# Turning the second softmax's shares with four wide transposes into another PSUM bank, in a decoder layer with routed experts

## The chip, the cores and the metric

The kernel runs on one core of a Trainium2 chip. Its engines are TensorE (PE, with its weight loads as PEld), VectorE (DVE), ScalarE (ACT), GpSimd (POOL) and SyncE (SP, which issues most transfers). The metric is the device time of one execution in microseconds; lower is better.

## The reference, cut to what matters

One decoder layer over 16 sequences of 128 tokens with 256 features: self-attention, a retention-like cross-attention, and a feed-forward stage with a router, shared experts and 8 routed experts. A layer norm follows each. The change lies in the router, which computes, for each of 2048 tokens:

```
scores = jax.nn.softmax(x @ gate_weight.T, axis=-1)
topk_w, topk_idx = jax.lax.top_k(scores, TOPK)                     # 6 of 64
w_dense = jnp.zeros((T, E), x.dtype).at[jnp.arange(T)[:, None], topk_idx].add(topk_w)
flat = w_dense[:, inv_mapping]                                     # (T, 8, 8)
scalar = flat.sum(-1)
soft = jax.nn.softmax(jnp.where(flat == 0, -1000000000.0, flat), axis=-1)
```

`soft` gives each token 8 shares for each of the 8 experts, 64 numbers in all. The experts use it as `x + w @ muW.T` and to weigh their low-rank terms. The shared part is `silu(x @ sh_gate_W.T) * (x @ sh_up_W.T) @ sh_down_W.T`.

## The kernel before, in words

The program has three stages, each a block of its own with a barrier behind it: self-attention (to about 402 us), cross-attention and routing in one block (`cross_and_route`, to about 556 us), and the routed experts. Every engine runs its own list of instructions in the order in which the code writes them; semaphores (`wait_ge`, `then_inc`) tie the engines together. [...] fp32 products are made of three matmuls each (`product`, L48 to L50), on operands split into a high and a low part.

The routing works on 4 chunks (c = 0 to 3) of 512 tokens, `CHUNKS` = 4, `CT` = 512, with `TT` = 4 tiles of 128 tokens each. For each chunk, PE runs these steps, in between those of its neighbours:

- `shared_in(c, k)`, k = 0 to 2: 12 matmuls of 512 columns into a gate and an up bank. ACT takes the silu of the gate bank (`shared`, L1164), DVE multiplies (L1347), ACT copies the product's high part (L1168), POOL subtracts its low part (L811). `shared_out(c)` multiplies by the down weights, two halves of 18 matmuls into the two banks of `y_bank`; DVE adds them to the residual (L1354).
- `logits(c)` (L988) into `token_bank`. DVE (`largest1`, L1366 and L1368), ACT (`exp1`, L1172) and DVE (`choose`, up to L1390) make the first softmax and the kept 6 of 64 scores, `kept`.
- `turn_kept(c)` (L1044): four transposes of `kept`, 64 columns each, into `turned_bank`. ACT (L1182), in the last chunk DVE (L1448), copies it to `keptT`.
- `flat(c)` (L1052): `keptT` times a one-hot matrix, into `token_bank`. ACT's `exp2` (L1178), DVE's `largest2` (L1396, and the mask L1398) and `soften` (up to L1412) make the second softmax `soft2`, 64 columns per tile of tokens. `logits(c + 1)` waits for the mask, since it writes the same bank.
- `soft_out(c)` (L1036): the shares are turned, so that they lie along the partitions. They go in two groups of `GR` = 32 rows. For each group (n = 0, 1) four transposes of 32 columns go into a bank of that group's own: in chunks 0 and 1 the two of `y_bank`, in chunks 2 and 3 a gate and an up bank. So it waits for `share_added` or `inner_ready`, which say that these are free.
- ACT's `soft_high(c)`: for each group three evictions of 32 rows and 512 columns, two to `softT` (L1188) and one to `softT32` (L1191), which SP stores to HBM (L793). DVE's `split_soft(c)`: for each group one subtraction (L1360), which needs ACT's copy and increments `softT_lo`.

The order on PE in the middle of it, for chunk c: `shared_in(c + 1, 0)`, `turn_kept(c)`, `shared_in(c + 1, 1)`, `flat(c)`, `shared_out(c)` with `logits(c + 1)` between its halves, `shared_in(c + 1, 2)`, `soft_out(c)`. At the end: `shared_in(3, 2)`, `logits(3)`, `shared_out(2)`, `soft_out(2)`, the first half of `shared_out(3)`, `turn_kept(3)`, `flat(3)`, the second half, `soft_out(3)`. On ACT `soft_high(c)` comes ahead of the silu of `shared(c + 2, 0)`, and `take_kept(c + 1)` behind that.

Of the kernel before, what the change touches and what calls it, by code (L numbers as in the profile page):

```python
# [6 lines left out]
F32 = mybir.dt.float32  # L7

F32R = mybir.dt.float32r
ACT = mybir.ActivationFunctionType  # L10
AX = mybir.AxisListType

P = 128
# [10 lines left out]
FK = E  # L24
CT = 512
CHUNKS = B * S // CT
TT = CT // P
SI = 3
# [580 lines left out]
GROUPS = 2  # L609
GR = F // GROUPS * F  # L610
# [38 lines left out]
def cross_and_route(nc, a, r, stats, ident, W, ctxT0, held, xT, xT32, Wroute, softT, share_of, soft_dram, stage, scale,  # L649
# [8 lines left out]
    with m.ctx:  # L658
# [33 lines left out]
        soft2 = m.sb("soft2", TT * FK)  # L692
# [4 lines left out]
        bank = [m.bank(f"bank{n}") for n in range(8)]  # L697
        gate_bank, up_bank, y_bank = [bank[0], bank[2]], [bank[1], bank[3]], [bank[4], bank[5]]
        token_bank, turned_bank = bank[6], bank[7]
        soft_bank = lambda c, n: (y_bank if c < CHUNKS - 2 else [(gate_bank, up_bank)[i][c % 2] for i in range(2)])[n]  # L700

        const_in, eps_ready, gram_ready, gram_out = (
            m.sem("const_in"), m.sem("eps_ready"), m.sem("gram_ready"), m.sem("gram_out"))
# [30 lines left out]
        soft_turned, softT32_ready, softT_lo = m.sem("soft_turned"), m.sem("softT32_ready"), m.sem("softT_lo")  # L734
        up_ready, silu_ready, inner_ready, inner_hi, inner_lo = (
            m.sem("up_ready"), m.sem("silu_ready"), m.sem("inner_ready"), m.sem("inner_hi"), m.sem("inner_lo"))
        share_y, share_added = m.sem("share_y"), m.sem("share_added")
# [113 lines left out]
        def _(pe):  # L851
# [9 lines left out]
            for h in range(XH):  # L861
                mm = pe.matmul(bank[4][:, h * HD:(h + 1) * HD], WhT[:, h * HD:(h + 1) * HD], WhT[:, h * HD:(h + 1) * HD],
                               start=True, stop=True)
            mm.then_inc(gram_ready, 1)
            for n in range(4 * CHUNKS):
                c, h = n // 4, n // 2 % 2
# [9 lines left out]
                else:  # L876
                    for b in range(CB):
                        mm = pe.matmul(bank[n % 4][:, b * HD:(b + 1) * HD], ctxT[c][:, h * CT + b * S:h * CT + (b + 1) * S],
                                       Wh[:, h * HD:(h + 1) * HD], start=True, stop=True)
# [129 lines left out]
            def shared_out(c, halves=range(2)):  # L1009
                pe.wait_ge(inner_lo, SI * (c + 1))  # L1010
                for i in halves:
                    if c == 0:
                        pe.wait_ge(turned2_lo, 2 * CHUNKS)
                    elif c < CHUNKS - 1:
                        pe.wait_ge(softT_lo, GROUPS * (c - 1) + i + 1)
                    else:
                        pe.wait_ge(share_added, 2 * (c - 1) + i + 1)
                    if c < CHUNKS - 2 and i:
                        logits(c + 1)
                    for j in range(2):  # L1020
                        t = 2 * i + j
                        for k in range(SI):
                            mm = product(pe, y_bank[i][:, j * D:(j + 1) * D], innerT[c % 2][k][:, t * P:(t + 1) * P],
                                         Wd[:, k * D:(k + 1) * D], first=k == 0, last=k == SI - 1)
                    mm.then_inc(share_y, 1)

            def soft_out(c):
                pe.wait_ge(soft2_ready, c + 1)
                for n in range(GROUPS):
                    if c < CHUNKS - 2:  # L1030
                        pe.wait_ge(share_added, 2 * c + n + 1)
                    else:
                        pe.wait_ge(inner_ready, SI * CHUNKS + c - CHUNKS + 1)
                    for t in range(TT):
                        at = (t * GROUPS + n) * GR
                        mm = pe.transpose(soft_bank(c, n)[0:GR, t * P:(t + 1) * P], soft2[:, at:at + GR], ident[:, :])  # L1036
                    mm.then_inc(soft_turned, 1)

            def turn_kept(c):
                pe.wait_ge(kept_ready, c + 1)  # L1040
                if c == 0:
                    pe.wait_ge(r_ready, 2 * CHUNKS)
                for t in range(TT):
                    mm = pe.transpose(turned_bank[0:E, t * P:(t + 1) * P], kept[:, t * E:(t + 1) * E], ident[:, :])  # L1044
                mm.then_inc(kept_turned, 1)
# [37 lines left out]
        def _(act):  # L1083
# [98 lines left out]
                act.activation(keptT[:, :], turned_bank[0:E, :], ACT.Copy).then_inc(keptT_ready, 1)  # L1182

            def soft_high(c):
                for n in range(GROUPS):
                    act.wait_ge(soft_turned, GROUPS * c + n + 1)
                    for at in (0, 2 * GR):
                        ins = act.activation(softT[n][at:at + GR, c * CT:(c + 1) * CT], soft_bank(c, n)[0:GR, :], ACT.Copy)  # L1188
                    if c:
                        act.wait_ge(soft_stored, 16 * GROUPS * c)  # L1190
                    act.activation(softT32[:, n * CT:(n + 1) * CT], soft_bank(c, n)[0:GR, :], ACT.Copy  # L1191
                                   ).then_inc(softT32_ready, 1)

            for n in (CHUNKS - 1, CHUNKS):
                deviation(n)
# [22 lines left out]
        def _(dve):  # L1218
# [30 lines left out]
            for h in range(XH):  # L1249
                c = slice(h * S, (h + 1) * S)  # L1250
# [98 lines left out]
            def shared_out(c, halves=range(2)):  # L1349
                for i in halves:  # L1350
                    t = c * TT + 2 * i
                    dve.wait_ge(share_y, 2 * c + i + 1)
                    two = r[:, t * D:(t + 2) * D]
                    dve.tensor_tensor(two, y_bank[i][:, :], two, ALU.add).then_inc(share_added, 1)  # L1354

            def split_soft(c):
                for n in range(GROUPS):
                    dve.wait_ge(softT32_ready, GROUPS * c + n + 1)
                    cols = slice(c * CT, (c + 1) * CT)
                    dve.tensor_tensor(softT[n][GR:2 * GR, cols], soft_bank(c, n)[0:GR, :], softT[n][0:GR, cols].bitcast(F32),  # L1360
                                      ALU.subtract).then_inc(softT_lo, 1)

            def largest1(c):
# [37 lines left out]
            def soften(c):  # L1401
                n = c + 1
                dve.wait_ge(masked_ready2, n)
                dve.tensor_reduce(mass2[:, :], e2_8, AX.X, ALU.add).then_inc(mass2_ready, 1)
                dve.wait_ge(mass2_ready, n)
                dve.tensor_scalar(mass2[:, :], mass2[:, :], 0.5, None, ALU.max).then_inc(guard_ready, 1)
                dve.wait_ge(guard_ready, n)
                dve.reciprocal(part2[:, :], mass2[:, :]).then_inc(part2_ready, 1)
                dve.wait_ge(part2_ready, n)
                if c:  # L1410
                    dve.wait_ge(soft_turned, GROUPS * c)
                dve.tensor_tensor(soft2[:, :].rearrange("p (t k) -> p t k", k=F), e2_8, wide(part2, TT * F, F), ALU.mult  # L1412
                                  ).then_inc(soft2_ready, 1)

# [22 lines left out]
            c = CHUNKS - 1  # L1437
# [6 lines left out]
            shared_out(c - 1, (0,))  # L1444
            choose(c)
            shared_out(c - 1, (1,))
            dve.wait_ge(kept_turned, c + 1)
            dve.tensor_copy(keptT[:, :], turned_bank[0:E, :]).then_inc(keptT_ready, 1)  # L1448
            split_soft(c - 1)
            shared_out(c, (0,))  # L1450
            largest2(c)
            soften(c)
# [612 lines left out]
```

## Time and profile before

| | |
|---|---|
| median of 3 runs | 941.39 us (939.25 to 943.43) |
| span of the profiled execution | 938.7 us |
| PE busy | 876.4 us, 93% |
| DVE busy | 626.4 us, 67% |
| ACT busy | 536.8 us, 57% |
| POOL busy | 352.6 us, 38% |
| routing part, 483 to 562 us | 79 us, PE busy for 64.8 |

The execution that was profiled has no time of its own beside its span; the runs lie 0.5 to 4.7 us above that span. "Busy" of PE counts matmuls from start to modelled end, which overlap: 128 columns in a row of many show as 0.27 us each though the next starts sooner. [...] Idle time before an instruction stands in brackets with what ended it. L numbers are lines of the kernel before.

### The profile page before, as it was taken

How to read it: one execution, taken by the hardware profiler on the slowest of the kernel's cores; microseconds unless marked ns; L12 is line 12 of the kernel's file. 1: busy time of each engine (PE TensorE's matmuls, PEld its weight loads, DVE VectorE, ACT ScalarE, POOL GpSimd, SP SyncE). 2: the span in 40 equal slices, each digit the busy share in tenths (PEclk: the TensorE clock that was granted, in tenths of full speed). 3: DMA queues.
4: the chain of work that ended last, by engine and by line, in shares of the span. 5: the costliest groups of instructions: out<-in, count | busy, mean ns of one | idle time of the engine just before them, and what ended most of it. 6: DMA issues, size and time to landing. Idle time of an engine off the chain costs nothing. (4 is left out here: it accounts for less than half of the span.)

```text
span 938.7 us, 15902 instructions
## 1 busy us (share of the span) xinstructions
PE 876.4 (93%) x5640; PEld 788.1 (84%) x5640; DVE 626.4 (67%) x1313; ACT 536.8 (57%) x1267; POOL 352.6 (38%) x258
## 2 busy tenths in 40 slices
PE   6799999999999999899898969999999999999993
PEld 6799999999999998687677767888888888888883
DVE  5656564646465656566655555888878788788886
ACT  5655555656464737316455546676656565667554
POOL 1722222222121313030245214674757575747431
PEclk9999999999999999999999989999999999999997
DMA  6300000000000000320000021202122120200002
GB/s 237 104 1 24 1 22 0 22 0 22 0 22 0 11 1 12 111 82 1 1 1 6 7 97 35 89 23 87 31 81 73 36 93 28 87 23 23 23 1 89
DMA packets 16828, 37.71 MB, mean 40 GB/s; under 512 B 2576, under 2 KB 7312, under 8 KB 15632
## 3 DMA queue, kind: packets, MB, share of 16 engines
q1 hardware_dynamic: 16144, 35.03, 10.9%
q0 software_dynamic: 640, 2.10, 0.7%
q8 instruction: 27, 0.44, 0.2%
q14 instruction: 17, 0.14, 0.0%
HBM read 34.50 MB, written 2.62 MB: 40 GB/s over the span
## 5 line engine op out<-in xcount | busy, mean ns | idle before, releaser
L242 POOL TENSOR_TENSOR att_probs<-att_probs,att_share 128x512 f32<-128x512 f32 x64 | 66.3, 1039 | 193.6 <-DVE att_share L528 193.6
L432 ACT ACTIVATE att_probs<-att_score,att_bias 128x128 f32<-128x128 f32 x256 | 90.5, 381 | 41.4 <-DVE att_bias L519 41.2
L1591 POOL TENSOR_TENSOR all_xT_lo<-moe_inner,all_xT_lo 128x512 fp32r<-128x512 f32 x64 | 82.6, 1291 | 83.2 <-ACT all_xT_lo L1777 80.6
L1583 POOL TENSOR_TENSOR all_xT_hi<-moe_xe,all_xT_hi 128x1024 fp32r<-128x1024 f32 x31 | 74.5, 2403 | 64.8 <-ACT all_xT_hi L1731 63.9
L565 DVE SCALAR_TENSOR_TENSOR att_OT_lo<-att_mix,att_bv,att_OT_hi 128x512 fp32r<-128x512 f32 x64 | 45.9, 750 | 58.2 <-ACT att_OT_hi L470 58.2
L1777 ACT ACTIVATE all_xT_lo<-moe_inner 128x512 fp32r<-128x512 f32 x64 | 40.3, 630 | 76.2 <-DVE moe_inner L1848 76.1
L470 ACT ACTIVATE att_OT_hi<-att_mix,att_bv 128x512 fp32r<-128x512 f32 x64 | 43.5, 703 | 66.4 <-PE att_mix L50 66.3
L48 PE MATMUL att_proj<-att_xT_hi,att_Wq_hi 128*128 128x256 f32 x256 | 74.9, 292 | 0.5
L48 PE MATMUL att_acc<-att_Wo_hi,att_OT_hi 128*128 128x256 f32 x256 | 73.1, 286 | 1.6 <-DVE att_OT_lo L565 1.6
L50 PE MATMUL att_proj<-att_xT_hi,att_Wq_lo 128*128 128x256 f32 x256 | 72.2, 282 | 0.0
L49 PE MATMUL att_proj<-att_xT_lo,att_Wq_hi 128*128 128x256 f32 x256 | 72.2, 282 | 0.0
L50 PE MATMUL att_acc<-att_Wo_hi,att_OT_lo 128*128 128x256 f32 x256 | 72.1, 282 | 0.0
L49 PE MATMUL att_acc<-att_Wo_lo,att_OT_hi 128*128 128x256 f32 x256 | 72.1, 281 | 0.0
L303 PEld LDWEIGHTS att_score<-att_KT,att_QT 128*128 128x128 f32 x512 | 60.9, 192 | 10.7 <-issue 6.4
L303 PE MATMUL att_score<-att_KT,att_QT 128*128 128x128 f32 x512 | 63.0, 277 | 6.0 <-DVE att_QT L509 3.8
L1848 DVE TENSOR_TENSOR moe_inner<-moe_gu,moe_silu 128x512 f32<-128x512 f32 x64 | 44.0, 688 | 27.0 <-PE moe_gu L1656 12.1
L448 ACT ACTIVATE att_PT_hi<-att_mix 128x512 fp32r<-128x512 f32 x64 | 37.8, 625 | 34.2 <-PE att_mix L361 34.2
L1810 DVE TENSOR_TENSOR moe_xe<-moe_xe,all_xT 128x512 f32<-128x512 f32 x64 | 44.3, 692 | 19.4 <-PE moe_xe L1630 18.4
L432 ACT ACTIVATION_READ_ACCUMULATOR att_probs<-att_score,att_bias 128x1 f32 x256 | 56.3, 220 | 0.0
L1858 DVE SCALAR_TENSOR_TENSOR all_r<-moe_y,moe_shares,all_r 128x256 f32<-128x256 f32 x128 | 52.8, 475 | 0.0
L1771 ACT ACTIVATE moe_silu<-moe_gu 128x512 f32<-128x512 f32 x64 | 37.8, 591 | 24.1 <-PE moe_gu L50 21.2
L48 PEld LDWEIGHTS att_acc<-att_Wo_hi,att_OT_hi 128*128 128x128 f32 x256 | 48.3, 189 | 2.3 <-DVE att_OT_lo L565 2.0
(288 smaller groups left out, 2859.6 us busy)
## 6 DMA issues: line engine op xcount, KB each, us to landing
all_stage<-in_expert_w SPq DMA_DIRECT2D x8, 1152.0 KB, 5.3
moe_spread<-soft_dram SPq DMA_DIRECT2D x64, 128.0 KB
all_scale<-in_expert_scale SPq DMA_DIRECT2D x8, 320.0 KB, 5.7
att_xT<-in_xT SPq DMA_DIRECT2D x8, 256.0 KB, 3.1
att_stage<-in_Wq SPq DMA_DIRECT2D x4, 512.0 KB, 5.0
att_stage<-in_Wo SPq DMA_DIRECT2D x4, 512.0 KB, 4.5
att_x_tok<-in_x_tok POOLq DMA_DIRECT2D x8, 256.0 KB, 3.1
out<-all_r SPq DMA_DIRECT2D x4, 512.0 KB, 3.0
```

The lines of the kernel that those rows point to most:

```text
L48: pe.matmul(out, left.hi, right.hi, start=first, stop=False, **more)
L49: pe.matmul(out, left.hi, right.lo, start=False, stop=False, **more)
L50: return pe.matmul(out, left.lo, right.hi, start=False, stop=last, **more)
L242: pool.tensor_tensor(p3, p3, each, ALU.mult).then_inc(prob_ready, 1)
L303: mm = pe.matmul(score[b][:, h * S:(h + 1) * S], QT[j % 2][:, h * TOK + b * S:h * TOK + (b + 1) * S], KT[:, j % KV * TOK + b * S:j % KV * ...
L432: ins = act.activation(p_[:, c], score[b][:, c], ACT.Exp, bias=bias[b][:, h:h + 1], scale=SCALE, accum_out=m_[:, h:h + 1])
L565: dve.scalar_tensor_tensor(o4(OT.lo), mix[b][:, :].rearrange("p (h q) -> p h q", h=G), bv[:, j:j + 1], o4(OT.hi).bitcast(F32), ALU.add, AL ...
L1583: pool.tensor_tensor(xe[u % 2].lo[:, :], xe32[:, :], xe[u % 2].hi[:, :].bitcast(F32), ALU.subtract).then_inc(xe_lo, 1)
L1591: pool.tensor_tensor(innerT[u % 2].lo[at], inner[at], innerT[u % 2].hi[at].bitcast(F32), ALU.subtract).then_inc(inner_lo, 1)
L1810: dve.tensor_tensor(xe32[:, k * CT:(k + 1) * CT], xe_bank[:, :], xT32[:, k * B * S + c * CT:k * B * S + (c + 1) * CT], ALU.add).then_inc(x ...
L1848: dve.tensor_tensor(inner[rows, cols], up, silu[rows, cols], ALU.mult).then_inc(inner_ready, 1)
L1858: dve.scalar_tensor_tensor(here, y_bank[t // 2][:, t % 2 * D:(t % 2 + 1) * D], shares[:, e * B + at:e * B + at + 1], here, ALU.mult, ALU.a ...
```

## The change

`soft_out` no longer turns group by group. For each tile of 128 tokens it turns all 64 columns of `soft2` at once, so that group 0 comes to lie on partitions 0 to 31 and group 1 on partitions 32 to 63 of one bank: `turned_bank`, which so far held only the turned choice. The waits for `y_bank` and the gate and up banks go; `turn_kept` of all chunks but the first gets waits for the readers of the shares, and in the last turn DVE's `split_soft(2)` stands ahead of its copy of `keptT`.

```diff
-        soft_bank = lambda c, n: (y_bank if c < CHUNKS - 2 else [(gate_bank, up_bank)[i][c % 2] for i in range(2)])[n]
+        soft_of = lambda n: turned_bank[n * GR:(n + 1) * GR, :]
...
             def shared_out(c, halves=range(2)):
...
                     if c == 0:
                         pe.wait_ge(turned2_lo, 2 * CHUNKS)
-                    elif c < CHUNKS - 1:
-                        pe.wait_ge(softT_lo, GROUPS * (c - 1) + i + 1)
                     else:
                         pe.wait_ge(share_added, 2 * (c - 1) + i + 1)
...
             def soft_out(c):
                 pe.wait_ge(soft2_ready, c + 1)
-                for n in range(GROUPS):
-                    if c < CHUNKS - 2:
-                        pe.wait_ge(share_added, 2 * c + n + 1)
-                    else:
-                        pe.wait_ge(inner_ready, SI * CHUNKS + c - CHUNKS + 1)
-                    for t in range(TT):
-                        at = (t * GROUPS + n) * GR
-                        mm = pe.transpose(soft_bank(c, n)[0:GR, t * P:(t + 1) * P], soft2[:, at:at + GR], ident[:, :])
-                    mm.then_inc(soft_turned, 1)
+                for t in range(TT):
+                    mm = pe.transpose(turned_bank[0:FK, t * P:(t + 1) * P], soft2[:, t * FK:(t + 1) * FK], ident[:, :])
+                mm.then_inc(soft_turned, 1)
 
             def turn_kept(c):
                 pe.wait_ge(kept_ready, c + 1)
-                if c == 0:
+                if c:
+                    pe.wait_ge(softT_lo, GROUPS * c)
+                    pe.wait_ge(softT32_ready, GROUPS * c)
+                else:
                     pe.wait_ge(r_ready, 2 * CHUNKS)
...
             def soft_high(c):
+                act.wait_ge(soft_turned, c + 1)
                 for n in range(GROUPS):
-                    act.wait_ge(soft_turned, GROUPS * c + n + 1)
                     for at in (0, 2 * GR):
-                        ins = act.activation(softT[n][at:at + GR, c * CT:(c + 1) * CT], soft_bank(c, n)[0:GR, :], ACT.Copy)
+                        ins = act.activation(softT[n][at:at + GR, c * CT:(c + 1) * CT], soft_of(n), ACT.Copy)
...
             shared_out(c - 1, (0,))
             choose(c)
             shared_out(c - 1, (1,))
+            split_soft(c - 1)
             dve.wait_ge(kept_turned, c + 1)
             dve.tensor_copy(keptT[:, :], turned_bank[0:E, :]).then_inc(keptT_ready, 1)
-            split_soft(c - 1)
             shared_out(c, (0,))
```

On PE, between the last matmuls of `shared_in(1, 2)` and `turn_kept(1)`, before (`cross_soft` here is `soft2`, `cross_kept` is `kept`; the order also lists the semaphores that a row waits for):

```order
L50 MATMUL cross_bank<-all_xT_hi,all_Wroute_lo 128x512
L1036 MATMUL cross_bank<-all_ident,cross_soft 32x128 [waits cross_share_added,cross_soft2_ready]
L1036 MATMUL cross_bank<-all_ident,cross_soft 32x128 x3
L1036 MATMUL cross_bank<-all_ident,cross_soft 32x128 [waits cross_share_added]
L1036 MATMUL cross_bank<-all_ident,cross_soft 32x128 x3
L48 MATMUL cross_bank<-all_xT_hi,all_Wroute_hi 128x512 [waits cross_inner_ready]
...
L1044 MATMUL cross_bank<-all_ident,cross_kept 64x128 [waits cross_kept_ready]
L1044 MATMUL cross_bank<-all_ident,cross_kept 64x128 x3
```

and after:

```order
L50 MATMUL cross_bank<-all_xT_hi,all_Wroute_lo 128x512
L1028 MATMUL cross_bank<-all_ident,cross_soft 64x128 [waits cross_soft2_ready]
L1028 MATMUL cross_bank<-all_ident,cross_soft 64x128 x3
L48 MATMUL cross_bank<-all_xT_hi,all_Wroute_hi 128x512 [waits cross_inner_ready]
...
L1039 MATMUL cross_bank<-all_ident,cross_kept 64x128 [waits cross_softT32_ready,cross_softT_lo,cross_kept_ready]
L1039 MATMUL cross_bank<-all_ident,cross_kept 64x128 x3
```

Between the two stand the 12 matmuls of `shared_in(2, 0)`, unchanged. The same stands at chunks 2 and 3.

On DVE in the last turn, before (L1354 adds a half of the shared output, L1396 opens `largest2(3)`):

```order
L1390 TENSOR_TENSOR cross_kept<-cross_soft,cross_rest 128x256 [waits cross_rest_ready]
L1354 TENSOR_TENSOR all_r<-cross_bank,all_r 128x512 [waits cross_share_y]
L1448 COPY cross_keptT<-cross_bank 64x512 [waits cross_kept_turned]
L1360 TENSOR_TENSOR all_softT<-cross_bank,all_softT 32x512 [waits cross_softT32_ready] x2
L1354 TENSOR_TENSOR all_r<-cross_bank,all_r 128x512 [waits cross_share_y]
L1396 TENSOR_REDUCE all_share_of<-cross_bank 128x32 [waits cross_exp2_ready]
```

and after:

```order
L1384 TENSOR_TENSOR cross_kept<-cross_soft,cross_rest 128x256 [waits cross_rest_ready]
L1348 TENSOR_TENSOR all_r<-cross_bank,all_r 128x512 [waits cross_share_y]
L1354 TENSOR_TENSOR all_softT<-cross_bank,all_softT 32x512 [waits cross_softT32_ready] x2
L1443 COPY cross_keptT<-cross_bank 64x512 [waits cross_kept_turned]
L1348 TENSOR_TENSOR all_r<-cross_bank,all_r 128x512 [waits cross_share_y]
L1390 TENSOR_REDUCE all_share_of<-cross_bank 128x32 [waits cross_exp2_ready]
```

The two subtractions of chunk 2 and the copy of `keptT` have changed places.

## Rows read from the trace of the kernel before

**Rows 1.** Busy time by stretch: us, then PE, PEld, DVE, ACT, POOL, PEclk, DMA
```profile
483.00:562.00 79.00, 64.81 (x398) 55.76 (x397) 44.36 (x126) 40.15 (x66) 28.94 (x25) 0.94 0.09 31
```

**Rows 2.** Timeline of PE (start us, us, instruction): the transposes
```profile
503.04 1.03 PE L1036 MATMUL cross_bank<-all_ident,cross_soft 128*32 128x128 f32 x8
...
506.68 0.60 PE L1044 MATMUL cross_bank<-all_ident,cross_kept 128*64 128x128 f32 x4
```

**Rows 3.** Timeline of PE, chunk 1, behind `turn_kept(1)`
```profile
509.64 0.39 PE L50 MATMUL cross_bank<-all_xT_hi,all_Wroute_lo 128*128 128x512 f32 x1
511.45 1.10 PE L1052 MATMUL cross_bank<-cross_onehot,cross_keptT 64*128 64x64 f32 x8 [1.43 <-ACT cross_keptT L1182]
...
515.85 1.97 PE L988 MATMUL cross_bank<-cross_Wr,all_xT 128*128 128x64 f32 x16 [1.06 <-issue]
```

**Rows 4.** Timeline of ACT and DVE, the same chunk
```profile
505.37 1.17 ACT L1188 ACTIVATE all_softT<-cross_bank 32x512 fp32r<-32x512 f32 x2
...
508.85 0.68 DVE L1360 TENSOR_TENSOR all_softT<-cross_bank,all_softT 32x512 fp32r<-32x512 f32 x1 [1.00 <-ACT all_softT L1191]
...
511.30 0.58 ACT L1164 ACTIVATE all_ctxT<-cross_bank 128x512 f32<-128x512 f32 x1
...
515.34 0.41 DVE L1398 SCALAR_TENSOR_TENSOR cross_e<-cross_bank,cross_e 128x256 f32<-128x256 f32 x1
```

**Rows 5.** Timeline of PE, then of ACT and DVE, chunk 2
```profile
527.79 0.60 PE L1044 MATMUL cross_bank<-all_ident,cross_kept 128*64 128x128 f32 x4
...
530.75 0.39 PE L50 MATMUL cross_bank<-all_xT_hi,all_Wroute_lo 128*128 128x512 f32 x1
532.53 1.10 PE L1052 MATMUL cross_bank<-cross_onehot,cross_keptT 64*128 64x64 f32 x8 [1.39 <-ACT cross_keptT L1182]
...
536.88 2.00 PE L988 MATMUL cross_bank<-cross_Wr,all_xT 128*128 128x64 f32 x16 [0.31 <-DVE cross_e L1398]
...
532.38 0.58 ACT L1164 ACTIVATE all_ctxT<-cross_bank 128x512 f32<-128x512 f32 x1
...
529.93 0.68 DVE L1360 TENSOR_TENSOR all_softT<-cross_bank,all_softT 32x512 fp32r<-32x512 f32 x1 [1.00 <-ACT all_softT L1191]
```

**Rows 6.** Timeline of PE, ACT and DVE, the last chunk
```profile
543.02 1.04 PE L1036 MATMUL cross_bank<-all_ident,cross_soft 128*32 128x128 f32 x8
...
546.02 0.60 PE L1044 MATMUL cross_bank<-all_ident,cross_kept 128*64 128x128 f32 x4
546.52 0.59 ACT L1191 ACTIVATE all_softT<-cross_bank 32x512 f32<-32x512 f32 x1
546.65 0.68 DVE L1448 COPY cross_keptT<-cross_bank 64x512 f32<-64x512 f32 x1 [1.24 <-PE cross_bank L1044]
...
547.39 1.10 PE L1052 MATMUL cross_bank<-cross_onehot,cross_keptT 64*128 64x64 f32 x8 [0.78 <-DVE cross_keptT L1448]
...
548.53 0.38 ACT L1178 ACTIVATE cross_e<-cross_bank 128x256 f32<-128x256 f32 x1 [1.42 <-PE cross_bank L1052]
...
549.28 0.41 DVE L1396 TENSOR_REDUCE all_share_of<-cross_bank 128x32 f32<-128x256 f32 x1
...
551.60 1.05 PE L1036 MATMUL cross_bank<-all_ident,cross_soft 128*32 128x128 f32 x8 [0.86 <-DVE cross_soft L1412]
552.25 1.18 ACT L1188 ACTIVATE all_softT<-cross_bank 32x512 fp32r<-32x512 f32 x2 [3.34 <-PE cross_bank L1036]
...
555.74 0.68 DVE L1360 TENSOR_TENSOR all_softT<-cross_bank,all_softT 32x512 fp32r<-32x512 f32 x1 [0.99 <-ACT all_softT L1191]
```

**Rows 7.** Busy time by stretch, columns as in rows 1: the granted clock
```profile
452.90:456.40 3.50, 1.24 (x10) 1.17 (x11) 2.21 (x6) 3.23 (x8) 0.00 (x0) 1.00 0.01 2
456.40:459.80 3.40, 3.40 (x10) 2.69 (x9) 1.60 (x3) 0.51 (x2) 1.98 (x1) 0.50 0.02 5
...
517.80:521.20 3.40, 3.40 (x18) 3.40 (x17) 0.91 (x3) 1.70 (x2) 0.00 (x0) 0.51 0.00 0
...
528.00:546.00 18.00, 16.31 (x114) 14.47 (x113) 10.44 (x31) 12.76 (x21) 6.28 (x6) 1.00 0.03 9
```

More of the change, by code:

```diff
@@ L1184, in soft_high @@
             def soft_high(c):
+                act.wait_ge(soft_turned, c + 1)
                 for n in range(GROUPS):
-                    act.wait_ge(soft_turned, GROUPS * c + n + 1)
                     for at in (0, 2 * GR):
-                        ins = act.activation(softT[n][at:at + GR, c * CT:(c + 1) * CT], soft_bank(c, n)[0:GR, :], ACT.Copy)
+                        ins = act.activation(softT[n][at:at + GR, c * CT:(c + 1) * CT], soft_of(n), ACT.Copy)
                     if c:
                         act.wait_ge(soft_stored, 16 * GROUPS * c)
-                    act.activation(softT32[:, n * CT:(n + 1) * CT], soft_bank(c, n)[0:GR, :], ACT.Copy
-                                   ).then_inc(softT32_ready, 1)
+                    act.activation(softT32[:, n * CT:(n + 1) * CT], soft_of(n), ACT.Copy).then_inc(softT32_ready, 1)
             for n in (CHUNKS - 1, CHUNKS):
@@ L1359, in split_soft @@
                     cols = slice(c * CT, (c + 1) * CT)
-                    dve.tensor_tensor(softT[n][GR:2 * GR, cols], soft_bank(c, n)[0:GR, :], softT[n][0:GR, cols].bitcast(F32),
+                    dve.tensor_tensor(softT[n][GR:2 * GR, cols], soft_of(n), softT[n][0:GR, cols].bitcast(F32),
                                       ALU.subtract).then_inc(softT_lo, 1)
@@ L1410, in soften @@
                 if c:
-                    dve.wait_ge(soft_turned, GROUPS * c)
+                    dve.wait_ge(soft_turned, c)
                 dve.tensor_tensor(soft2[:, :].rearrange("p (t k) -> p t k", k=F), e2_8, wide(part2, TT * F, F), ALU.mult
```

## The prediction

> **What bounds the kernel now.** I read the page first: TensorE (PE) is busy for 93% of the span, so what PE does or waits for is what sets the time. The change touches only the second stage's routing part, so I read the stretch from 483 to 562 us next [rows 1]: 79 us, in which PE is busy for 64.8, DVE for 44.4 and ACT for 40.2. PE leads but is not saturated, so about 14 us are waits. The timeline of that stretch, engine by engine, gives their places.
>
> In every chunk PE runs ahead until it needs something that comes round through ACT and DVE. In chunk 1 it idles 1.43 us before `flat` (L1052), since ACT turns to the copy of `keptT` late, and 1.06 us before the next `logits` (L988) [rows 3]. That second wait is the end of a chain over three engines: ACT's silu (L1164) at 511.30, DVE's product, ACT's copy, a table load, the exponential, and DVE's mask (L1398), which starts at 515.34 and ends at 515.75; `logits` starts at 515.85 [rows 3, 4]. So from that silu to `logits` it is 4.55 us of fixed chain. Chunk 2 has the same pattern [rows 5]: silu at 532.38, `logits` at 536.88, 4.50 us. The last chunk is nearly all chain [rows 6].
>
> **The transposes.** Eight transposes of 32 columns take 1.03 us, four of 64 columns, as `turn_kept` already does them, 0.60 [rows 2]. So 0.43 us of PE time goes per chunk, 1.7 us in four chunks if all of it were on the path. ACT gains nothing: its first eviction waited for the first four of the eight; in the last chunk it starts 0.65 us after them (551.60 to 552.25), and DVE's copy 0.63 us after the four of 64 columns (546.02 to 546.65) [rows 6]. The six ACT evictions and two DVE subtractions per chunk stay, with the same shapes. In chunk 3 the second four were hidden beside ACT, so nothing there. What the 0.43 us is worth in chunks 0 to 2 depends on the next thing PE does.
>
> **The waits that go.** `soft_out` no longer waits for `share_added` or `inner_ready`, and `shared_out` waits for `share_added` in place of `softT_lo`. PE shows no idle time that these ended: before `soft_out` it idles only in the last chunk, for DVE's `soft2` (L1412) [rows 6], which still comes last. Worth 0.
>
> **The wait that comes.** The shares now lie in the bank of the turned choice. So `turn_kept` of chunk c may start only when DVE has subtracted both groups of chunk c-1 out of it (`softT_lo`). Behind it in PE's queue stand all later matmuls, and behind those ACT's silu and the chain above.
>
> Chunk 1. `turn_kept` started at 506.68 [rows 2]. The second subtraction (L1360) runs from 508.85 to 509.53 [rows 4], and PE follows DVE by 0.06 us (546.65 + 0.68 to 547.39 in rows 6). So it starts at 509.59, 2.91 us later, and with the 0.43 us saved ahead of it PE idles 3.34 us: the saving is swallowed. ACT's evictions before that subtraction don't move, for ACT reaches the first at 505.37, after other work, long after the transposes [rows 4]. The following 12 matmuls end at 510.03 now [rows 3], at 512.94 then; silu can start 0.06 us later, at 513.00, instead of 511.30: **+1.70 us**. `flat`'s old idle time of 1.43 us is taken in by this (that is why it is not 2.91), and the chain of 4.55 us carries the 1.70 to `logits`.
>
> Chunk 2. The subtraction ends at 529.93 + 0.68 = 530.61, so `turn_kept` starts at 530.67. It was at 527.79, and the last of the 12 matmuls behind it started at 530.75 [rows 5]; all of that moves by 2.88 us, its end from 531.14 to 534.02, silu from 532.38 to 534.08: **+1.70**, again carried on to `logits` (PE's own work would be done 0.9 us before the mask).
>
> Last chunk. `soft_out` of chunk 2 (543.02) and ACT's evictions behind it move by these 1.70. ACT's last eviction started at 546.52 and took 0.59, so it ends at 547.11 + 1.70 = 548.81; DVE's subtraction, which the change puts ahead of the copy of `keptT`, ends 0.70 later, at 549.51, and `turn_kept` starts at 549.57 instead of 546.02: 3.55 later, of which 1.85 is new. From there all is chain: copy, `flat`, exponential. At the mask DVE gains a little, since its two subtractions and an addition no longer stand between the copy and L1396: the exponential (L1178) ended at 548.91 and L1396 started at 549.28, now 0.04 behind it; 0.33 us back. So **+1.52** here, and the end of the stage (the subtraction at 555.74) moves by 1.70 + 1.70 + 1.52 = **+4.9 us**. The expert stage starts on a barrier and is otherwise the same. The next stage's weights (expert 1) are asked for some 2 to 3 us later in the last chunk, but so is the barrier; 0.
>
> **One bank for two readers.** DVE now subtracts rows 0 to 31 while ACT evicts rows 32 to 63 of the same bank. No row has two engines on one bank. If one held up the other for the 0.68 us of the subtraction [rows 4], it would be 0.68 per chunk on the path of three chunks, at most 2.0 us; below 0 is excluded, since no instruction gets shorter. I take 0, as the nearest row has the two run side by side, though on two banks, at their full rates (ACT's 0.59 from 546.52 beside DVE's 0.68 from 546.65) [rows 6]. [...]
>
> **The clock.** [...] Between 528 and 546 it stayed at 1.00 in spite of 1.39 us of idle time [rows 5, 7]. A dip of 3.4 us at half clock costs up to 1.7 us. The change makes three gaps that are longer than any in this part so far: 3.3 us in chunks 1 and 2, and in the last chunk 2.3 us followed, after four short transposes, by another. Bounds: -1.7 (the dip at 517.8 doesn't come back, and no new one comes) to +5.1 (one after each gap). I take +0.8, half a dip net: two of the three places with gaps in these rows saw one, which would be two new dips, but a gap in the last chunk leaves little PE work for a dip to slow, and the old one may go.
>
> **The sum.** +4.9 + 0.8 = +5.7 us. The profiled execution has a span of 938.7 us; the runs are at 939.25 to 943.43, so their median, 941.4, lies 2.7 above it, for what lies around the span and for dips that fall otherwise. Added to the median: **947.1 us**.
>
> **The rivals.**
> *Waits only, no dip.* The same three waits, the clock stays up and the old dip is gone: +4.9 - 1.7 = +3.2, 944.6. For it: the idle time of 1.39 us without a dip. Against: the two dips, of which one came after shorter gaps than the new ones. Chance 0.2.
> *A dip after every gap.* +4.9 + 5.1 = +10.0, 951.4. For it: 456.4, where 1.24 of 3.5 us was too little [rows 7]; a gap of 3.3 us leaves less. Against: a dip costs only what PE then had to do. Chance 0.15. [...]
> *The wait only moves idle time.* PE's old gaps at `flat` and `logits` take in the new one if silu's chain is not what `logits` waits for: chunk 1 costs 0, chunk 2 about 0.7, the last chunk 1.5; +2.2, 943.6, not slower. It decides at the silu of the chunk: it needs PE to be through with the 12 matmuls before 511.3. The rows put their end at 512.94. Chance 0.1.
> *The wait is met on arrival.* If ACT and DVE emptied the bank before PE comes (by 506.2, against 509.53 in rows 4), the 0.43 us of chunks 0 to 2 would count, and the dip might go: -1.3 to -3.0, about 939. ACT's six evictions of 0.58 would have to begin at 502, before the transposes. Chance 0.03.
> That the transposes aren't merged can be left out: the order of the changed kernel has them.
>
> **Chances and range.** The forecast, 945.5 to 949, has 0.52. The range is 942.5 to 951.5: from the case of moved idle time less a microsecond for the spread of the runs, to the case of a dip after each gap. A measurement of this kernel can tell about 0.5%, 4.7 us, from no change. Over that lie nearly all of the forecast and the case of dips: slower 0.63; within it the two cases of +2 and +3 us and the low end of the forecast, 0.35; faster 0.02.
>
> **What would show it.** In the changed kernel's timeline: PE idle for about 3.3 us before `turn_kept` of chunks 1 and 2, ended by DVE's L1354; no idle time before `flat` there; ACT's silu behind it 1.7 us later than now; in the last chunk `turn_kept` 4.9 us after `soft_out` of chunk 2 (3.0 now). ACT and DVE instructions on the shared bank keep 0.58 and 0.68 us. The granted clock shows how many dips fall behind the gaps. I am wrong if `turn_kept` starts at once, if `flat` still waits for `keptT`, or if the stage ends less than 3 us later at an equal clock.

## The result, and the profile after

| | median | runs |
|---|---|---|
| before | 941.36 us | 938.98 to 943.43 (5) |
| changed | 953.74 us | 952.18 to 955.15 (5) |

The medians are 12.4 us apart. The ratio is 1.0121, 95% interval 1.0102 to 1.0140, which is 11.4 us (9.6 to 13.2): the five runs of before used here are a little faster than most later ones, whose medians are 942.0 to 942.6. So the change costs some 11 to 12 us. The forecast was 947.1, 5.7 us more than before, with a range up to 951.5: it had the sign and about half of the size. The profiled execution of the changed kernel has a span of 951.3 us and took 953.01; the time lies 1.7 us above the span.

The line of its page on busy time by engine shows that no work came: PE has 5.6 us more of busy time in spite of 16 matmuls less (5640 and 876.4 before), because some of it ran at a granted clock of 0.50, in the stretches shown below.

```profile
PE 882.0 (93%) x5624; PEld 792.3 (83%) x5624; DVE 628.6 (66%) x1313; ACT 537.5 (57%) x1267; POOL 352.2 (37%) x258
```

PE's timeline of the changed kernel, at the places of [rows 2, 3, 5, 6] (start us, us, instruction, idle time before it). L1028 is `soft_out`, L1039 `turn_kept`, L1047 `flat`, L988 `logits`, L1624 the experts' first product; the matmuls between them are left out:

```profile
506.35 0.60 PE L1028 MATMUL cross_bank<-all_ident,cross_soft 128*64 128x128 f32 x4
513.07 0.81 PE L1039 MATMUL cross_bank<-all_ident,cross_kept 128*64 128x128 f32 x4 [3.39 <-DVE all_softT L1354]
517.96 1.10 PE L1047 MATMUL cross_bank<-cross_onehot,cross_keptT 64*128 64x64 f32 x8
522.64 1.97 PE L988 MATMUL cross_bank<-cross_Wr,all_xT 128*128 128x64 f32 x16 [1.34 <-issue]
529.31 0.60 PE L1028 MATMUL cross_bank<-all_ident,cross_soft 128*64 128x128 f32 x4
536.04 0.60 PE L1039 MATMUL cross_bank<-all_ident,cross_kept 128*64 128x128 f32 x4 [3.39 <-DVE all_softT L1354]
540.90 1.10 PE L1047 MATMUL cross_bank<-cross_onehot,cross_keptT 64*128 64x64 f32 x8
545.54 2.00 PE L988 MATMUL cross_bank<-cross_Wr,all_xT 128*128 128x64 f32 x16 [0.57 <-DVE cross_e L1392]
551.52 0.60 PE L1028 MATMUL cross_bank<-all_ident,cross_soft 128*64 128x128 f32 x4
556.57 0.60 PE L1039 MATMUL cross_bank<-all_ident,cross_kept 128*64 128x128 f32 x4 [2.32 <-DVE all_softT L1354]
557.94 1.97 PE L1047 MATMUL cross_bank<-cross_onehot,cross_keptT 64*128 64x64 f32 x8 [0.78 <-DVE cross_keptT L1443]
563.84 0.93 PE L1028 MATMUL cross_bank<-all_ident,cross_soft 128*64 128x128 f32 x4
570.79 0.76 PE L1624 MATMUL moe_xe<-all_softT,all_W_hi 96*128 96x512 f32 x1 [6.02 <-PEq L85]
```

The three new waits are there, with 3.39, 3.39 and 2.32 us of idle time, where 3.34, about 3.3 and 2.3 were forecast. The idle time before `flat` in chunks 1 and 2 is gone, as forecast. What was not forecast stands in the time from `turn_kept` to `flat`: 4.89 us in chunk 1 and 4.86 in chunk 2, where the transposes and the twelve matmuls took 3.35 us in before, from 506.68 to 510.03 [rows 2, 3]; and in `flat` of the last chunk, 1.97 us long where it was 1.10 [rows 6].

The view of busy time by stretch (columns as in rows 1, the granted clock behind POOL) tells why. PE is busy throughout the first two stretches, at a granted clock of 0.50, half of the 1.00 that before shows from 528 to 546 [rows 7]; such a stretch is called a dip here. Each of the three begins 0.2 to 1.2 us after PE has come back from its gap (`turn_kept` at 513.07, 536.04 and 556.57):

```profile
513.30:516.70 3.40, 3.40 (x12) 2.69 (x10) 0.39 (x1) 1.11 (x2) 2.27 (x2) 0.50 0.08 24
...
537.20:540.60 3.40, 3.40 (x10) 2.58 (x8) 0.00 (x0) 0.60 (x2) 2.41 (x3) 0.50 0.02 6
...
557.70:564.50 6.80, 6.56 (x30) 6.29 (x30) 3.34 (x9) 0.38 (x1) 0.00 (x0) 0.50 0.57 220
```

In this profile even `soft_out(0)`, which comes before anything the change delays, stands 3.31 us later than before (506.35 against 503.04). That is not the change: two dips that the first profile of before did not have lie ahead of it (0.50 granted from 45.7 to 49.1 and from 499.7 to 503.1), and the second profile of before, below, has them too (0.50 from 46.1 to 49.4 and from 500.0 to 503.4), with `soft_out(0)` at 506.88. So I compare from `soft_out(0)` on.

### The profile page after: what moved, and what is told of

Its sections match the earlier page's. It is cut to its first block and busy times, and to the rows that moved or that the text cites. A ratio compares the mean times of both kernels' runs of the same rounds, so it can differ in the third digit from the quotient of the medians.

```text
span 951.3 us, 15869 instructions
## 1 busy us (share of the span) xinstructions
PE 882.0 (93%) x5624; PEld 792.3 (83%) x5624; DVE 628.6 (66%) x1313; ACT 537.5 (57%) x1267; POOL 352.2 (37%) x258
```

## The experiments

Eleven runs: nine edited kernels, each timed beside the kernel before on the same chip, and the changed kernel and the one before, unedited, run once more for a second profile. The kernel before measured 942.0 us beside the first four, 942.6 beside the next four and 942.6 beside the last three.

**The wait alone.** The kernel before, its narrow transposes and its banks, with the new wait:

```diff
             def turn_kept(c):
                 pe.wait_ge(kept_ready, c + 1)
-                if c == 0:
+                if c:
+                    pe.wait_ge(softT_lo, GROUPS * c)
+                else:
                     pe.wait_ge(r_ready, 2 * CHUNKS)
...
+            split_soft(c - 1)
             dve.wait_ge(kept_turned, c + 1)
             dve.tensor_copy(keptT[:, :], turned_bank[0:E, :]).then_inc(keptT_ready, 1)
-            split_soft(c - 1)
```

> The kernel before with only turn_kept's new wait for softT_lo in chunks 1 to 3, and with split_soft(2) ahead of the copy of keptT in the last turn, as the change has it; eight narrow transposes and two banks as before. Theory (the new wait, and the clock dips behind its gaps, are the whole loss): PE idles 2.9 us before turn_kept of chunks 1 and 2 and 1.9 us in the last chunk; chain +4.9 us, dips behind the gaps +4 to +6: 950 to 953, nearly the 953.7 of the changed kernel. Rival (one bank with two readers, or the wide transposes, carry a large part): +5 us or less, 946.

Measured: 950.18 us (949.45 to 952.59), ratio 1.0087 [1.0069, 1.0105], +8.2 us. Its PE timeline:

```profile
503.59 1.03 PE L1036 MATMUL cross_bank<-all_ident,cross_soft 128*32 128x128 f32 x8
510.21 0.60 PE L1046 MATMUL cross_bank<-all_ident,cross_kept 128*64 128x128 f32 x4 [2.83 <-DVE all_softT L1362]
515.10 1.10 PE L1054 MATMUL cross_bank<-cross_onehot,cross_keptT 64*128 64x64 f32 x8
...
534.67 0.60 PE L1046 MATMUL cross_bank<-all_ident,cross_kept 128*64 128x128 f32 x4 [2.86 <-DVE all_softT L1362]
...
555.26 0.60 PE L1046 MATMUL cross_bank<-all_ident,cross_kept 128*64 128x128 f32 x4 [1.80 <-DVE all_softT L1362]
...
562.54 1.11 PE L1036 MATMUL cross_bank<-all_ident,cross_soft 128*32 128x128 f32 x8
569.09 0.77 PE L1632 MATMUL moe_xe<-all_softT,all_W_hi 96*128 96x512 f32 x1 [5.45 <-PEq L85]
```

and its busy time by stretch behind the three gaps, columns as above:

```profile
511.50:514.90 3.40, 3.40 (x10) 2.37 (x8) 0.00 (x0) 0.44 (x1) 2.64 (x2) 0.50 0.02 5
535.40:538.80 3.40, 3.40 (x10) 2.66 (x9) 0.00 (x0) 0.99 (x2) 2.41 (x3) 0.50 0.05 14
555.90:562.70 6.80, 6.07 (x27) 5.88 (x28) 3.41 (x8) 0.38 (x1) 0.00 (x0) 0.50 0.61 229
```

From `soft_out(0)` to the experts it takes 65.50 us, 10.4 more than before. Two thirds and more of the loss come with the wait and nothing else of the change. The gaps of 2.8 us, not 3.4, also show that the 0.43 us saved by the wide transposes went into waiting (the other 0.12 is a later release of the bank, see below).

**The wide transposes alone,** into one bank that was used for the shares before:

```diff
-        soft_of = lambda n: turned_bank[n * GR:(n + 1) * GR, :]
+        wide_bank = lambda c: y_bank[0] if c < CHUNKS - 2 else gate_bank[c % 2]
+        soft_of = lambda c, n: wide_bank(c)[n * GR:(n + 1) * GR, :]
...
-                if c:
-                    pe.wait_ge(softT_lo, GROUPS * c)
-                    pe.wait_ge(softT32_ready, GROUPS * c)
-                else:
+                if c == 0:
                     pe.wait_ge(r_ready, 2 * CHUNKS)
```

> The changed kernel's four transposes of 64 columns, but into one of the banks used before (the first y bank in chunks 0 and 1, a gate bank in 2 and 3), so turn_kept has no new wait. Theory: PE's 0.43 us per chunk is saved, at most 1.3 us of it on the path, and the rest of the loss is gone: 940 to 942, same as before. Rival (the shared bank or the wide transposes cost): 944 or more, with ACT's evictions of 0.58 us longer or further apart.

Measured: 942.79 us (941.09 to 947.05), ratio 1.0013 [0.9997, 1.0029]: no difference that can be told, though the expected 940 to 942 was missed by a little. Even without the new wait, the saved time goes into waiting in chunks 1 and 2: PE idles 2.04 us before `flat` in both, where it idled 1.43 and 1.39 before [rows 3, 5]. In its profile only the way from `soft_out(2)` to `soft_out(3)` is shorter, 8.20 us for 8.58, and the longer gap in chunk 2 has a dip 2 us behind it (granted 0.50 from 536.0 to 539.3). `flat` in chunk 1:

```profile
512.75 1.10 PE L1051 MATMUL cross_bank<-cross_onehot,cross_keptT 64*128 64x64 f32 x8 [2.04 <-ACT cross_keptT L1181]
```

**The wait in one chunk.** As `wait_only`, with `if c == 1:` in place of `if c:`, and DVE's order as before:

> The kernel before with turn_kept's wait in chunk 1 only. Theory with dips: +1.7 us of chain and +1.6 us for a dip right behind the gap, less up to 1.6 for a dip that would otherwise have come later in the chunk: 943 to 945. Rival (no dip belongs to the gap): +1.7, 943.1, with the granted clock at 1.00 behind turn_kept(1).

Measured: 946.06 us (943.01 to 948.98), ratio 1.0040 [1.0021, 1.0058], +4.0. In its profile the gap is 2.83 us, and from `soft_out(0)` (506.73) to `logits(2)` (522.91) it takes 16.18 us, 3.37 more than before: take off the 1.70 forecast for the chain and 1.67 are left, with the granted clock at 0.50 from 513.9 to 517.2. The expected range, 943 to 945, was too low by 1 us; the chain alone, 1.7 us, lies below the interval (2.0 to 5.5 us).

**The changed kernel with PE kept busy in the gaps,** first try. The matmuls of `ident` by `ident` go into a y bank that nobody reads at that time:

```diff
             def turn_kept(c):
+                if c:
+                    pe.wait_ge(share_added, 2 * c)
+                    keep_busy(pe, y_bank[1], ident, 18 if c == CHUNKS - 1 else 26)
                 pe.wait_ge(kept_ready, c + 1)
...
                 mm.then_inc(kept_turned, 1)
+                if c == CHUNKS - 1:
+                    keep_busy(pe, y_bank[1], ident, 6)
```

> The changed kernel with matmuls of the identity into the idle second y bank while PE would wait: 26 ahead of turn_kept in chunks 1 and 2, 18 in the last and 6 behind it. They add no wait on the path. Theory (dips behind the gaps cost some 5 us of the 12): 948 to 949.5, the granted clock at 1.00 behind all three. Rival (the loss is wait and chain alone, dips are chance): 953 to 954, as the changed kernel.

Measured: 954.81 us (951.48 to 956.02), which looks like the rival's number. It is a fault of the experiment, as its timeline shows: each fp32 matmul of 128 columns runs as two instructions, 26 calls were 52 of them and 5.96 us, and they held `turn_kept` back to 516.25, long after the bank was free.

```profile
507.27 0.60 PE L1028 MATMUL cross_bank<-all_ident,cross_soft 128*64 128x128 f32 x4
510.44 5.96 PE L57 MATMUL cross_bank<-all_ident 128*128 128x128 f32 x52
516.25 0.60 PE L1042 MATMUL cross_bank<-all_ident,cross_kept 128*64 128x128 f32 x4
```

**The same, with half as many** (`9 if c == CHUNKS - 1 else 13`, and 3):

> The changed kernel with identity matmuls in the gaps, half as many as in the run before it, where a call proved to be two records and 0.23 us: 13 calls ahead of turn_kept in chunks 1 and 2 (3.0 of 3.4 us), 9 in the last chunk (2.1 of 2.3) and 3 behind it (0.7 of 0.8). Theory (dips behind the new gaps cost 1.6 + 1.6 + 2.3 us): 948 to 950, clock at 1.00 behind the gaps. Rival (dips are chance, the dummies change nothing): 953 to 954.

Measured: 948.54 us (944.82 to 949.54), ratio 1.0057 [1.0038, 1.0076]. This kernel has more work on PE than the changed one, and its median is 5.2 us lower; by the two ratios, each against before in its own series, it is 6.0 us. Its PE timeline:

```profile
507.23 0.60 PE L1028 MATMUL cross_bank<-all_ident,cross_soft 128*64 128x128 f32 x4
510.40 3.06 PE L57 MATMUL cross_bank<-all_ident 128*128 128x128 f32 x26
513.96 0.60 PE L1042 MATMUL cross_bank<-all_ident,cross_kept 128*64 128x128 f32 x4 [0.50 <-issue]
517.22 1.10 PE L1052 MATMUL cross_bank<-cross_onehot,cross_keptT 64*128 64x64 f32 x8
...
555.79 1.10 PE L1052 MATMUL cross_bank<-cross_onehot,cross_keptT 64*128 64x64 f32 x8
559.67 0.63 PE L1028 MATMUL cross_bank<-all_ident,cross_soft 128*64 128x128 f32 x4 [0.52 <-DVE cross_soft L1411]
566.32 0.77 PE L1629 MATMUL moe_xe<-all_softT,all_W_hi 96*128 96x512 f32 x1 [6.02 <-PEq L85]
```

The same kernel's busy time by stretch, columns as above, from the first filled gap to `flat(3)` and from there on:

```profile
510.00:555.80 45.80, 42.53 (x298) 38.04 (x296) 23.02 (x66) 26.38 (x41) 15.32 (x13) 1.00 0.04 11
...
555.80:562.00 6.20, 3.97 (x30) 3.44 (x30) 3.26 (x8) 2.03 (x4) 0.00 (x0) 1.00 0.62 235
```

`turn_kept` comes 6.73 us after `soft_out(0)`, as in the changed kernel (6.72), so the wait is as long as it was; but `flat` follows it by 3.26 us instead of 4.89, at a granted clock of 1.00, and in the last chunk `soft_out` follows `flat` by 3.88 instead of 5.90.

**The wait moved to where PE needs it less.** The changed kernel with the order on PE changed in chunks 1 and 2:

```diff
                 shared_in(c + 1, 0)
-                turn_kept(c)
+                if c == 0:
+                    turn_kept(c)
                 shared_in(c + 1, 1)
+                if c:
+                    turn_kept(c)
```

> The changed kernel with turn_kept behind shared_in(c+1, 1) instead of ahead of it in chunks 1 and 2; PE then comes to it 2.8 us later and the bank is nearly empty. Theory: the gaps of 3.4 us shrink to 0.6, silu is not late, both chunks' +1.9 and their dips go; the last chunk's loss of some 4 us stays: 945 to 947. Rival (the loss sits elsewhere, in the shared bank or in the last chunk's chain): 950 or more.

Measured: 947.09 us (943.88 to 950.55), ratio 1.0050 [1.0029, 1.0071], at the upper end of the expected range. The gaps shrink to 0.68 and 0.44 us. From `soft_out(0)` (505.15) to `logits(2)` (518.10) it takes 12.95 us against 12.81 before, and from `soft_out(1)` (528.62) to `logits(3)` (541.28) 12.66 against 12.73: the loss of both chunks in these stretches is gone. The last chunk's stays, 12.32 us from `soft_out(2)` to `soft_out(3)` against 8.58, with 0.51 granted from 553.8 to 560.6. But between them, from `logits(2)` (518.10) to `soft_out(1)` (528.62), this profile has 10.52 us against 8.30: the granted clock is 0.50 from 516.1 to 526.3, behind the idle times of 0.68 and 1.22 us that are left in chunk 1. So the order takes the wait away, and not every dip.

```profile
511.88 0.60 PE L1039 MATMUL cross_bank<-all_ident,cross_kept 128*64 128x128 f32 x4 [0.68 <-DVE all_softT L1357]
513.70 1.10 PE L1047 MATMUL cross_bank<-cross_onehot,cross_keptT 64*128 64x64 f32 x8 [1.22 <-ACT cross_keptT L1180]
...
552.46 0.60 PE L1039 MATMUL cross_bank<-all_ident,cross_kept 128*64 128x128 f32 x4 [2.39 <-DVE all_softT L1357]
553.83 1.96 PE L1047 MATMUL cross_bank<-cross_onehot,cross_keptT 64*128 64x64 f32 x8 [0.78 <-DVE cross_keptT L1446]
```

**The wait in the last chunk alone,** in the kernel before, with DVE's two subtractions and the copy changed round there:

> The kernel before with turn_kept's wait and the swapped order on DVE in the last chunk only. Theory: +1.5 us of chain, and up to 2.3 for shared_out(3)'s second half and the last transposes at half clock: 943.5 to 946. Rival (no dip belongs to it): +1.5, 943.5 or less, and the clock at 1.00 behind turn_kept(3).

Measured: 946.77 us (944.53 to 950.23), ratio 1.0040 [1.0023, 1.0057]: 4.1 us between the medians, a little over the range. In its profile the gap is 1.87 us, `flat` takes 1.96 and `soft_out(2)` to `soft_out(3)` 12.23 us, 3.65 more than before: the 1.5 of the chain and 2.1 for the dip (granted 0.51 from 555.3 to 562.0). The profiled execution is the slowest of the seven, 950.23 us; it has another 10 us at a granted clock of 0.50 in chunk 1, from 517.5 to 527.6, where this kernel is the one before and its own idle time before `flat` is 1.41 us.

**Second profiles.** The changed kernel and the kernel before once more, unedited:

> The changed kernel once more, for a second profile. Theory (every one of the three new gaps is followed by a dip, the dips at about 46 and 500 us are chance): dips right behind turn_kept of chunks 1 and 2 and behind turn_kept(3), 951 to 955 us. Rival (dips at these places were chance too): one or more of them gone.

> The kernel before once more, for a second profile. Theory: evictions, waits and chain to 0.1 us as in the first profile; the dip at 517.8 us may be gone or stand at another of its own gaps, so the stretch between turn_kept(0) and the experts is 69.6 to 73 us long. Rival (dips are fixed to places): the same one dip at 517.8.

Measured: the changed kernel 951.05 us, before 943.07. The changed kernel has the same three gaps (3.39, 3.39, 2.39) and a dip behind each:

```profile
511.00:514.40 3.40, 3.40 (x9) 2.62 (x9) 0.00 (x0) 0.70 (x2) 2.64 (x2) 0.52 0.04 13
534.90:538.30 3.40, 3.40 (x11) 2.63 (x10) 0.19 (x1) 1.11 (x2) 2.39 (x3) 0.51 0.06 19
555.40:562.20 6.80, 6.03 (x29) 5.50 (x27) 3.42 (x8) 0.38 (x1) 0.00 (x0) 0.51 0.63 231
```

In the kernel before a dip came at 517.1 in the second profile (0.50 granted to 520.5), against 517.8 in the first (0.51 to 521.2), but the kernel stood 3.8 us earlier in its steps, and so it cost less. In the first it slowed the matmuls behind `logits(2)`, and from there to `soft_out(1)` it took 8.30 us; in the second it fell for the most part on matmuls ahead of the idle time before `logits(2)`, which took the delay in: 12.87 us from `soft_out(0)` to `logits(2)`, and 6.99 from there on (519.75 to 526.74). Against the 12.81 and 6.68 us of undisturbed stretches one dip was worth 1.6 us and the other 0.4. The other stretches agree between two profiles of a kernel to 0.15 us, but for the changed kernel's last (6.95 and 6.62).

**The idle times that the kernel before has itself.** Five calls of `keep_busy` ahead of `flat` in chunks 1 and 2, four ahead of `logits` in chunks 0 and 1:

```diff
+            def fill(c, n):
+                if c < CHUNKS - 1:
+                    if c:
+                        pe.wait_ge(softT_lo, GROUPS * c)
+                    else:
+                        pe.wait_ge(turned2_lo, 2 * CHUNKS)
+                    keep_busy(pe, y_bank[1], ident, n)
...
             def flat(c):
+                if c:
+                    fill(c, 5)
...
                     if c < CHUNKS - 2 and i:
+                        fill(c, 4)
                         logits(c + 1)
```

> The kernel before with identity matmuls in the idle times that it has itself: 5 calls ahead of flat in chunks 1 and 2 (1.15 of 1.4 us), 4 ahead of logits in chunks 0 and 1 (0.9 of 1.06). Theory (gaps of this length see a dip now and then, 1.6 us each): 1 to 2 us faster than before, 940 to 941. Rival: no change or, where a dummy holds up a matmul, slower, 942 to 943.

Measured: 940.75 us (938.92 to 942.39), ratio 0.9980 [0.9964, 0.9996], a gain of 1.9 us between the medians.

**And three more.** On top of it, six calls ahead of `turn_x2` in the last two chunks of the cross-attention, and three behind `turn_kept(3)`:

```diff
+                if c > 1:
+                    pe.wait_ge(r_ready, 2 * c)
+                    keep_busy(pe, bank[7], ident, 6)
                 if c:
                     turn_x2(c - 1)
...
                 mm.then_inc(kept_turned, 1)
+                if c == CHUNKS - 1:
+                    pe.wait_ge(share_added, 2 * c)
+                    keep_busy(pe, y_bank[1], ident, 3)
```

> before_busy, and identity matmuls in three more idle times of its own: 6 calls ahead of the turning of x2 in the last two chunks of the cross-attention (1.4 of 2.1 to 2.4 us) and 3 behind turn_kept(3) (0.7 of 0.8). Theory: the dip at 456 us, which nearly every profile has, goes too, 1.6 us: 938 to 939.5. Rival (the dummies start late and hold up the transposes): 941 or more.

Measured: 937.44 us (937.25 to 938.46), ratio 0.9948 [0.9934, 0.9961]: 5.2 us faster than the kernel before and 16 faster than the changed one, and the closest runs of all. It was a little better than expected. Its granted clock stays up through the whole second stage and the routing:

```profile
402.00:483.00 81.00, 74.04 (x452) 65.37 (x452) 51.04 (x152) 39.43 (x87) 15.52 (x6) 1.00 0.05 20
483.00:551.00 68.00, 63.26 (x421) 55.15 (x419) 40.36 (x119) 37.55 (x62) 27.25 (x23) 1.00 0.08 29
```

## Why the prediction was wrong, step by step

The times from one of PE's steps to the next, in us, from the starts in each kernel's timeline. The column "by the prediction" is before plus its terms without the clock:

| from, to | before | by the prediction | changed | changed, again | gaps filled (half as many) | wait alone |
|---|---|---|---|---|---|---|
| `soft_out(0)`, `logits(2)` | 12.81 | 14.51 | 16.29 | 16.27 | 14.67 | 16.19 |
| `logits(2)`, `soft_out(1)` | 8.30 | 8.30 | 6.67 | 8.27 | 6.68 | 8.24 |
| `soft_out(1)`, `logits(3)` | 12.73 | 14.43 | 16.23 | 16.24 | 14.65 | 16.15 |
| `logits(3)`, `soft_out(2)` | 6.14 | 6.14 | 5.98 | 6.13 | 6.13 | 6.13 |
| `soft_out(2)`, `soft_out(3)` | 8.58 | 10.10 | 12.32 | 12.35 | 10.31 | 12.24 |
| `soft_out(3)`, experts | 6.50 | 6.50 | 6.95 | 6.62 | 6.65 | 6.55 |
| sum | 55.06 | 59.98 | 64.44 | 65.88 | 59.09 | 65.50 |

- **The transposes** took 0.60 instead of 1.03 us and were worth nothing. Right for the changed kernel, where the wait swallows them; and in `wide_old_bank`, without the wait, they make no difference that can be told.
- **The waits that go** were put at 0, and nothing speaks against it: neither kernel's PE timeline has idle time that they ended. They were not tested by themselves.
- **The wait that comes: right in place, and nearly in size.** With the clock held up by `after_busy2` it costs 1.86, 1.92 and 1.73 us in the three stretches, 5.5 in all, where +1.70, +1.70 and +1.52 were put down. `wait_one` and `wait_last` show the first and the last place by themselves, and `after_late` that both of the first two go when PE comes to the wait later.
- **One bank for two readers** was taken at 0 between 0 and 2.0. ACT's evictions come 0.1 us further apart; the changed kernel's timeline of ACT and DVE in chunk 1, which answers to [rows 4]:

```profile
508.68 1.17 ACT L1183 ACTIVATE all_softT<-cross_bank 32x512 fp32r<-32x512 f32 x2
509.86 0.59 ACT L1186 ACTIVATE all_softT<-cross_bank 32x512 f32<-32x512 f32 x1
510.47 1.19 ACT L1183 ACTIVATE all_softT<-cross_bank 32x512 fp32r<-32x512 f32 x2
510.48 0.68 DVE L1354 TENSOR_TENSOR all_softT<-cross_bank,all_softT 32x512 fp32r<-32x512 f32 x1 [2.37 <-ACT all_softT L1186]
511.67 0.59 ACT L1186 ACTIVATE all_softT<-cross_bank 32x512 f32<-32x512 f32 x1
512.28 0.68 DVE L1354 TENSOR_TENSOR all_softT<-cross_bank,all_softT 32x512 fp32r<-32x512 f32 x1 [1.13 <-ACT all_softT L1186]
```

  From the first eviction to the second subtraction it is 3.60 us; it was 3.48 (505.37 to 508.85). The second group starts 0.61 us after the last eviction of the first, when that has ended. The subtraction keeps its 0.68 us and runs fully beside ACT's eviction out of the same bank. So in these rows the two readers don't hold each other up for the length of an instruction: two evictions take 1.19 us beside the subtraction and 1.17 without it. Three times 0.12 us are 0.36 of the 0.6 us between the 4.9 forecast and the 5.5 measured; the rest is not placed. `wide_old_bank` has the same spacing of 0.61 us in another bank, so it is not the turned bank as such; but there too both groups lie in one bank, and in before, with a bank for each, it is 0.50 (506.55 to 507.05). So the forecast of 0 for one bank may be short by these 0.12 us per chunk; the cause was not tried.
- **The clock is the step that failed.** It was put at +0.8, half a dip net, with two of three places seeing one. There was a dip behind each of the three gaps, in both profiles of the changed kernel (0.50 to 0.52 granted) and in that of `wait_only` (0.50); `wait_one`, `wait_last` and the last chunk of `after_late` show one behind the single gap that they have (0.50, 0.51 and 0.51). There is none behind the filled ones (1.00 from 510.0 to 562.0 in `after_busy2`). The changed kernel against `after_busy2`, same stretches: 1.60 to 1.62, 1.58 to 1.59, and 2.01 to 2.04 us, 5.2 in all, where +0.8 was put down; the whole kernels differ by 5.2 us in their medians and by 6.0 in their ratios. I had reasoned from idle times of 1.39 to 1.43 us in before, of which one was followed by a dip (0.51 granted from 517.8 to 521.2), and did not give the new ones, two of them more than twice as long, more than a chance each. The row of 456.4 in [rows 7], 0.50 granted behind 3.5 us in which PE was busy for 1.24, should have weighed more.
- **In the last chunk I had the wrong excuse.** I wrote that there "a gap in the last chunk leaves little PE work for a dip to slow". But `flat`, half of `shared_out(3)` and the last transposes stand on the path there, and they cost 2.0 us, more than in the others.
- **The rivals.** The nearest was the dip after every gap, 951.4, with a chance of 0.15. The traces agree with it, with 0.50 to 0.52 granted in the six stretches shown for the changed kernel; and the gap of 1.8 us, the last of `wait_only`, has a dip behind it too (0.50 from 555.9 to 562.7). This rival's +10.0 us was near the 10.7 of the profiles, but it was made up otherwise: 4.9 and 5.1, where 5.5 and 5.2 were measured in the three stretches. The case of moved idle time fell: silu did come late, at 518.07, after PE's twelve matmuls, and `logits` followed it by 4.57 us (4.55 before).
- **The sum.** By the two profiles each, the stretch from `soft_out(0)` on costs 10.7 us: 65.16 on average against 54.46 (55.06 and 53.85). The ratio says 11.4, and its interval, 9.6 to 13.2 us, holds the 10.7; whether the runs differ by more than the profiles is not shown. `wait_only`, whose stretch is as long as the changed kernel's, is 3 us nearer to before, and the mean granted clock of its executions shows where to look: 0.984 in four of six (spans of 947.8 to 948.7 us), 0.980 and 0.978 in the others (949.7, the profiled one, and 950.9). The changed kernel has 0.975 to 0.980 in all of its six (949.4 to 953.5). At a like clock the two are equally long; most executions of `wait_only` had fewer dips than its profile. Whether it is those behind the gaps that they lack is open, since only one was profiled.

## What to carry to other kernels

Price a bank that is reused sooner by who empties it last and what stands behind the waiting instruction, not by the instructions saved; here 0.43 us saved per chunk stood against gaps of 2.3 to 3.4. Then price the gap twice: its own chain, and the lower clock that PE comes back to (0.50 to 0.52 granted behind the three gaps here), which was about as dear as the wait (5.2 against 5.5 us). How dear a single dip is depends on whether idle time stands behind it (0.4 or 1.6 us in the kernel before). Where a short gap can't be removed, matmuls into a free bank that end before the wait does are worth trying, with their true length read from a trace first.

## What I had not expected of the hardware

- The kernel before pays for its own short gaps: filling seven of them (0.8 to 2.4 us each) with dummy matmuls made it 5.2 us faster, ratio 0.9948 [0.9934, 0.9961], and its six runs lie within 1.2 us of each other, where the eleven of before beside them lie within 5.3. The mean granted clock is 0.988 to 0.990 in the six and 0.980 to 0.987 in the eleven.
- A dip is not always 3.4 us. Behind the last gap it lasted 6.8 us in both profiles of the changed kernel, 0.50 and 0.51 granted, as it did at the barrier ahead of the experts in before (555.4 to 562.2, 0.50), and in chunk 1 of `wait_last` and `after_late` some 10 us at 0.50, behind idle times of 1.4 us and less.
- An fp32 matmul of 128 columns by 128 stands in the trace as two, 0.23 us together (52 in 5.96 us).
- Dips at about 46 and 500 us (0.50 granted, 3.3 to 3.4 us each) came in the first profile of the changed kernel and in the second of before, and not in the other two: a single pair of profiles would have put 3.3 us on the change that are not its own.
